# A graph layer with routed experts on one core: buffer fills issued by SyncE, reordered VectorE steps, and unread TensorE products

### What is the reference?

```python
def step(acc, params):                       # over the 8 experts
    w1, bb1, w2, bb2, we = params
    h = gelu(xf @ w1 + bb1)                  # 128 -> 256
    return acc + we[:, None] * (h @ w2 + bb2), None

# graph layer: 128 graphs of 128 nodes, 128 features
n = layernorm(x)
msg = einsum('bij,biu->bju', adj, n @ W_msg) / degree    # 0 where the degree is 0
x = x + relu(n @ W_upd + msg + bias)
# mixture of experts: every token takes its best 2 of 8
xf = layernorm(x)
probs = softmax(xf @ gate_w + gate_b)
cw = probs kept at the top 2, 0 elsewhere
x = x + scan of step over (W1, b1, W2, b2, cw.T)
```

### Which lines change?

Five edits. The first layer norm's groups of 1 and 3 tiles become groups of 1, 1 and 2, with the weights centred one step later. Tile 0 is projected on TensorE before tile 1 is transposed, and ScalarE copies tile 0's projection before tile 1's transpose. VectorE's steps of one pass are put in another order: row statistics go between the degree steps, routing steps go between other work, some of them ahead of the graph output. All 28 zero fills are issued by SyncE, four ahead of the first rows, four behind the first four tiles' rows, and then one in each tile of stage two (before: 4 by SyncE, 8 by ScalarE, 16 by GpSimd, all between the stages). TensorE multiplies the identity by itself, 14 times before the first weights are needed and 18 times after the last scatter; nothing reads these products.

```diff
@@ -37,7 +37,7 @@
 W1_ROW = 2 * H + HC
 
 
-NORM_GROUPS = [1, 3] + 7 * [4]
+NORM_GROUPS = [1, 1, 2] + 7 * [4]
 ROUTE_GROUPS = [1, 1, 2] + 5 * [4] + 4 * [2]
 SIZES = sorted(set(ROUTE_GROUPS))
 MOST = 4 * G
@@ -56,8 +56,7 @@
 SHARES = {1: [27], 2: [18, 27], 3: [9, 18, 27], 4: [9, 18, 27, 27]}
 
 
-SP_FILLS = 4
-ACT_FILLS = 12
+FILL_AHEAD = 4
 
 ROWS_AHEAD = 3
 ROWS_RING = 8
@@ -390,10 +389,6 @@
             at = NP * sum(G * m + 1 for m in SIZES if m < n)
             return goes_on[:, at:at + NP * (G * n + 1)]
 
-        def fill(engine, at, p):
-            engine.dma_start(scratch[bass.ds(at, SLOTS)].rearrange("(q s) c -> q (s c)", s=SUB), zeros[:])\
-                  .then_inc(filled[p], 16)
-
         @block.sync
         def _(sp):
             def load_x(k):
@@ -433,12 +428,16 @@
             for k in range(TILES - X_RING + ADJ_RING, TILES):
                 load_adj(k)
 
+            def fill(p):
+
+                if p < NP:
+                    at = sp.value_load(fill_row[0:1, p:p + 1], min_val=0, max_val=NP * REGION - SLOTS)
+                    sp.dma_start(scratch[bass.ds(at, SLOTS)].rearrange("(q s) c -> q (s c)", s=SUB), zeros[:])\
+                      .then_inc(filled[p], 16)
 
             sp.wait_ge(fill_ready, 1)
-            _, at = nc.values_load_multi_w_load_instructions(
-                fill_row[0:1, 0:SP_FILLS], engines=[mybir.EngineType.SP], min_val=0, max_val=NP * REGION - SLOTS)
-            for p in range(SP_FILLS):
-                fill(sp, at[p], p)
+            for p in range(FILL_AHEAD):
+                fill(p)
 
             planned = {}
 
@@ -471,10 +470,13 @@
             sp.wait_ge(scattered, 16 * GRAPHS)
             for t in range(W1_RING):
                 load_rows(t)
+            for t in range(W1_RING):
+                fill(t + FILL_AHEAD)
             for t in range(W1_RING, PTILES):
                 read_plan(t)
                 load_rows(t)
                 load_w1(t)
+                fill(t + FILL_AHEAD)
 
             for i in range(OUT_RING):
                 sp.wait_ge(out_stored[i], 32 * len(range(i, PTILES, OUT_RING)))
@@ -552,14 +554,6 @@
                                                 None, bounds_check=NP * REGION - 1, oob_is_err=False)\
                             .then_inc(scattered, 16)
 
-            pool.wait_ge(fill_ready, 1)
-            for first_p in range(ACT_FILLS, NP, 8):
-                _, at = nc.values_load_multi_w_load_instructions(
-                    fill_row[0:1, first_p:first_p + 8], engines=[mybir.EngineType.Pool],
-                    min_val=0, max_val=NP * REGION - SLOTS)
-                for i in range(8):
-                    fill(pool, at[i], first_p + i)
-
             for t in range(PTILES):
                 pool.wait_ge(result_ready, t + 1)
                 for s in range(SUB):
@@ -631,12 +625,15 @@
 
             for k in range(-STATS_AHEAD, TILES + 1):
                 powers_of = takes_powers(k)
+                if k == -1:
+                    keep_h(0, 0)
+                    keep_h(0, 1)
                 if inside(k + 2) and k + 2 > 0:
                     keep_xt1(k + 2)
                 if powers_of is not None and not TAKES_LATE[powers_of]:
                     take_powers(powers_of)
                     take_second_power(powers_of)
-                if inside(k + 1):
+                if inside(k + 1) and k >= 0:
                     keep_h(k + 1, 0)
                     keep_h(k + 1, 1)
                 if inside(k):
@@ -648,8 +645,8 @@
                 if norm_ends(k) is not None:
                     first_guess(norm_ends(k))
                 if k == -STATS_AHEAD:
-
                     normalise(0)
+                if k == 1 - STATS_AHEAD:
                     keep_xt1(0)
                 if ends(ROUTE_GROUPS, k) is not None:
                     second_guess(ends(ROUTE_GROUPS, k))
@@ -661,14 +658,6 @@
                     nc.scalar.activation(w1_block[:, :, 0:H], w1_raw[:], ACT.Copy).then_inc(w1_hi_ready, 1)
 
             nc.scalar.preload_act_table_set("gelu_and_others")
-            act.wait_ge(fill_ready, 1)
-            act.wait_ge(plan_consts, 1)
-            _, at = nc.values_load_multi_w_load_instructions(
-                fill_row[0:1, SP_FILLS:ACT_FILLS], engines=[mybir.EngineType.Activation],
-                min_val=0, max_val=NP * REGION - SLOTS)
-            for p in range(SP_FILLS, ACT_FILLS):
-                fill(act, at[p - SP_FILLS], p)
-
             def round_xt(t):
                 act.wait_ge(xt_done, t + 1)
                 wait(act, hid_done, 2 * (t - 1))
@@ -964,52 +953,57 @@
                             route(routed, step)
                             step += 1
 
+                def routes_early(count):
+
+                    if second_dev is None:
+                        routes(count)
+
                 degrees(k, 1)
+                row_statistics(early, 0)
+                degrees(k, 2)
+                row_statistics(early, 1)
+                degrees(k, 3)
                 first_norm(norm_dev, 6)
-                degrees(k, 2)
-                first_norm(norm_dev, 7)
-                degrees(k, 3)
-                row_statistics(early, 0)
+                second_norm(second_dev, 6)
+                routes_early(1)
                 if inside(k):
                     mean_messages(k)
-                first_norm(norm_dev, 8)
-                row_statistics(early, 1)
+                first_norm(norm_dev, 7)
+                second_norm(second_dev, 7)
+                routes_early(1)
                 if inside(k):
                     graph_output(k)
+                first_norm(norm_dev, 8)
+                second_norm(second_dev, 8)
+                row_statistics(early, 2)
                 first_norm(norm_dev, 9)
-                second_norm(second_dev, 6)
-                row_statistics(early, 2)
+                second_norm(second_dev, 9)
+                routes_early(1)
+                output_statistics(k, 0)
                 first_norm(norm_dev, 10)
-                second_norm(second_dev, 7)
-                row_statistics(early, 3)
-                second_norm(second_dev, 8)
-                row_statistics(late, 0)
-                row_statistics(late, 1)
-                output_statistics(k, 0)
-                second_norm(second_dev, 9)
-                row_statistics(late, 2)
-                row_statistics(late, 3)
+                routes(1)
                 output_statistics(k, 1)
                 routes(1)
+                row_statistics(early, 3)
+                routes(1)
+                for g in range(G):
+                    row_statistics(late, g)
+                output_statistics(k, 2)
+                routes(1)
                 first_norm(norm, 1)
-                routes(1)
                 first_norm(norm, 2)
                 first_norm(norm, 3)
-                routes(1)
-                output_statistics(k, 2)
+                output_statistics(k, 3)
                 routes(1)
                 first_norm(norm, 4)
-                output_statistics(k, 3)
-                routes(1)
-                first_norm(norm, 5)
-                routes(1)
                 second_norm(second, 1)
                 second_norm(second, 2)
                 second_norm(second, 3)
+                first_norm(norm, 5)
                 second_norm(second, 4)
                 routes(1)
                 second_norm(second, 5)
-                if k == 1 - STATS_AHEAD:
+                if k == 2 - STATS_AHEAD:
                     centre_weights()
                 routes(ROUTE)
 
@@ -1154,7 +1148,10 @@
 
         @block.tensor
         def _(pe):
+
             pe.wait_ge(consts_ready, 1)
+            for _ in range(14):
+                nc.tensor.matmul(ps_gate[:, 0:P], ident[:], ident[:], start=True, stop=True)
             pe.wait_ge(w_in, 3 * 16)
             nc.tensor.matmul(ps_place[:, 0:2 * P + E], mean_of[:], w_all[:], start=True, stop=True).then_inc(mean_done, 1)
 
@@ -1217,9 +1214,12 @@
                                  skip_group_check=True).then_inc(place_done, 1)
 
             for k in range(-STATS_AHEAD, TILES + 1):
+
+                if k == -1:
+                    project(0)
                 if inside(k + 2):
                     turn_xn1(k + 2)
-                if inside(k + 1):
+                if inside(k + 1) and k >= 0:
                     project(k + 1)
                 if inside(k):
                     turn_x2(k)
@@ -1274,6 +1274,10 @@
 
             pe.wait_ge(plan_ready, 6)
             pe.wait_ge(w2_in, 3 * 16)
+
+            pe.wait_ge(scattered, 16 * GRAPHS)
+            for _ in range(18):
+                nc.tensor.matmul(ps_y[1][:, 0, 0], ident[:], ident[:], start=True, stop=True)
             word = None
             for t in range(-2, PTILES):
                 if 0 <= t + 2 < PTILES:
```

### What does the profiler show before the change?

One profiled execution on the slowest core, in us unless ns is written; L12 is line 12 of the kernel. 1 busy time (PEld: TensorE's weight loads), 2 busy tenths in 40 slices (PEclk: granted clock), 3 DMA queues, 4 the chain that ended last, 5 costly groups with the idle time before them and its releaser, 6 DMA issues.

```text
span 609.1 us, 15623 instructions
## 1 busy us (share of the span) xinstructions
PE 505.0 (83%) x3810; PEld 467.5 (77%) x3810; DVE 514.0 (84%) x2176; ACT 332.1 (55%) x812; POOL 331.7 (54%) x375
## 2 busy tenths in 40 slices
PE   1858888888888884108999999999999999999992
PEld 0647666677666673008999999999999999999992
DVE  5599889989998888606988999989889989998982
ACT  4757476777775652004555555555555555555550
POOL 3024142755767777473555555555555565555554
PEclk9988799999997886557999999999999999999997
DMA  7944833444311111596776777787777787777720
GB/s 225 238 122 135 265 105 91 147 121 134 115 42 49 56 51 54 147 256 187 222 224 198 221 212 218 240 235 234 218 214 238 222 235 221 210 213 231 202 81 1
DMA packets 92200, 104.00 MB, mean 171 GB/s; under 512 B 14035, under 2 KB 63469, under 8 KB 92112
## 3 DMA queue, kind: packets, MB, share of 16 engines
q1 hardware_dynamic: 79168, 80.27, 46.4%
q0 software_dynamic: 11216, 21.44, 10.7%
q10 hardware_dynamic: 1728, 1.29, 0.9%
HBM read 79.90 MB, written 26.56 MB: 175 GB/s over the span
## 4 chain that ended last, share of the span: by engine, by line
DVE 64%; issue 14%; PE 9%; DVEq 4%; DMA 2%; POOL 2%; ACT 2%; POOLq 1%; ACTq 0%; SPq 0%
DVE xn L1102 8%; DVE with_low L1110 8%; DVE plus_low L1130 8%; DVE with_both L1115 7%; DVE xt_lo L1094 5%; DVE pre L775 5%; PE ps_h L1175 4%; DVE st L792 3%; DVE st L712 2%; DVE result L1135 2%; DVEq L1115 2%; DVE pay_early L783 2%; ACT xn L583 1%; POOL scratch L551 1%; DVEq L1110 1%
## 5 line engine op out<-in xcount | busy, mean ns | idle before, releaser
L566 POOL DMA_INDIRECT out<-result,out_at x182 | 183.3, 1007 | 142.4 <-DVE result L1135 112.2
L1271 PE MATMUL ps_y<-w_all,gel 128*128 x1456 | 177.0, 275 | 0.0
L1271 PEld LDWEIGHTS ps_y<-w_all,gel 128*128 128x128 f32 x1456 | 170.0, 192 | 0.0
L682 ACT ACTIVATE gel<-ps_hid,w_s 128x256 f32<-128x256 f32 x364 | 143.0, 475 | 32.4 <-PE ps_hid L1262 31.4
L551 POOL DMA_INDIRECT scratch<-pay_early,rows_at x80 | 82.0, 1025 | 105.7 <-issue 54.9
L675 ACT ACTIVATE xt_hi<-ps_xt 128x256 fp32r<-128x256 f32 x91 | 35.0, 385 | 139.7 <-PE ps_xt L1248 136.2
L1260 PE MATMUL ps_hid<-xt_hi,w_s 128*128 128x256 f32 x364 | 110.6, 304 | 0.0
L1261 PE MATMUL ps_hid<-xt_lo,w_s 128*128 128x256 f32 x364 | 102.9, 283 | 0.0
L1262 PE MATMUL ps_hid<-xt_hi,w_s 128*128 128x256 f32 x364 | 102.7, 282 | 0.0
L1115 DVE SCALAR_TENSOR_TENSOR with_both<-b_rows,pay_c,with_low 128x128 f32<-128x128 f32 x182 | 56.0, 349 | 25.9 <-DVE with_low L1110 25.9
L1175 PE MATMUL ps_h<-w_c,xt 128*128 128x256 f32 x256 | 71.8, 431 | 0.0
(11 more groups left out here) (169 smaller groups left out, 716.6 us busy)
## 6 DMA issues: line engine op xcount, KB each, us to landing
w_s<-w_dram SPq DMA_DIRECT2D x182, 257.0 KB
pay_c<-scratch SPq DMA_DIRECT2D x91, 133.0 KB
xs<-in_x SPq DMA_DIRECT2D x32, 256.0 KB, 3.5
adjs<-in_adj SPq DMA_DIRECT2D x32, 256.0 KB, 3.9
out<-result,out_at POOLq DMA_INDIRECT x182
scratch<-zeros POOLq DMA_DIRECT2D x16, 133.0 KB, 4.8
w_dram<-w_block POOLq DMA_DIRECT2D x1, 2056.0 KB, 9.3
scratch<-pay_early,rows_at POOLq DMA_INDIRECT x80
```

What stands on the lines that cost most here:

```text
L566: pool.indirect_dma_start(out_rows, bass.IndirectOffsetOnAxis(out_at[:, t % OUT_RING, s:s + 1], 0), result[:, t % OUT_RING, s], None, boun ...
L682: last = nc.scalar.activation(gel[:, t % 2, HC * i + c], ps_hid[:, t % 2, i, c], ACT.Gelu, bias=bias[:, c:c + 1])
L1271: last = nc.tensor.matmul(ps_y[t % 2][:, s, i], gel[:, t % 2, HC * i + c, s * P:s * P + P], w2_all[:, c, bass.ds(e * P, P)], start=c == 0, ...
```

### How fast was the old version?

| | before |
|---|---|
| median of 3 runs | 610.99 us (609.18 to 612.07) |
| the profiled execution's own time | 610.77 us |
| span in its profile | 609.1 us |
| mean granted TensorE clock | 0.927 |
| busy: PE, DVE, ACT, POOL | 505.0, 514.0, 332.1, 331.7 us |
| DVE busy in 100 to 150 us, in 150 to 200 us | 47.23, 46.83 of 50 us |
| PE busy in 340 to 600 us (DMA share) | 257.03 of 260 us (0.72) |
| granted clock at 240 to 280 us, 280 to 290 us, from 290 us | 0.50, 0.93, 1.00 |

### Did it help?

The kernel now needs 2.7% more time.

| | before | after |
|---|---|---|
| median | 611.45 us (609.18 to 612.07, 4 runs) | 627.41 us (624.54 to 629.87, 4 runs) |
| ratio to before | 1 | 1.0266 (95%: 1.0213 to 1.0319) |
| span of the profiled execution | 609.1 us | 622.7 us |
| mean granted TensorE clock | 0.927 | 0.942 |
| first reads of rows | 270.20 us | 261.15 us |

What follows compares the result with a forecast made beforehand. Stage one was taken as bound by VectorE, stage two by TensorE, with both waiting at the first tiles and the handover. Sum: 611 - 4.5 - 7 - 5.5 = 594 us, range 580 to 607 us.

Steps and rivals of the forecast that it cites:

- The fills in stage two: Stage two: the 24 zero fills moved there meet a DMA share of 0.72 and prefetched tiles, counted as zero.
- The first tiles: Start of stage one: tile 0's projection can start about 4 to 5 us sooner, counted as 4.5 us off.
- The order of VectorE's steps: Stage one: separating dependent degree and routing steps saves at most 20 us in all, counted as 7 us.
- The handover: Between the stages: four fills there save 4 us from the scatters and 1.5 us from the rows.
- The unread products: Handover: may hold TensorE a little past the first rows, but give back its slow clock of 5 us: zero.
- The strongest way to slower: Stage one: routing steps ahead of the graph output delay aggregations, 25 us over 32 tiles, 626 us; slower by over 0.5%: 0.09.

### Why was the prediction wrong?

The forecast was 594 us; 627.41 us was measured. The main cause is that moving the zero fills into stage two on SyncE made SyncE's instruction stream the slowest thing there. Putting only the fills back as they were brought the changed kernel to 607.22 us; moving only the fills in the kernel before took it to 626.21 us.

- **The fills in stage two were counted as zero, because the DMA engines were at a share of 0.72 and tiles are fetched ahead. This step failed, by about 22 us.** It asked whether the DMA engines had room, and not whether the engine that issues the transfers had. SyncE reads a tile's plan, issues its rows and two weight loads, and did that every 3.45 us on average, without a wait, where TensorE took 3.50 us a tile: almost nothing was left. One more address read and one more issue, 1.1 us, made it 4.36 us in its quickest tiles and 4.82 us on average; the 20 fills take 22.8 us of SyncE's time in the trace. Tiles fetched ahead cover a late transfer, but not a slower rate that lasts 20 tiles. With the same fills issued by ScalarE in the same tiles, the kernel took 605.46 us; with SyncE merely reading the addresses as well, 618.76 us. So the reads alone make 11 to 13 us of the loss; the rest goes with the issue of the fill, and what its place in SyncE's queue adds was not measured by itself. The Trainium skill, "DMA: Bandwidth & Descriptors", section "Issuing engines are not separate DMA queues", says that issuing from several engines only saves the sequencer's time for it, which it calls usually small relative to the DMA itself. Here that time, 1.1 us with the address read, is about half of the 2.5 us that a fill takes from issue to landing (median of 28), and it decides 22 us. The same page's section "Latency and other measured facts" gives a `tensor_load` a floor of about 600 ns. The trace does not show that floor: the TENSOR_LOAD records of a fill's address last 0.28 us (median of 28), and the read takes 0.58 us (median) only with the steps that follow it.
- **The first tiles were to win 4.5 us, by projecting tile 0 ahead of tile 1's transpose.** Right in its mechanism and a little large: the projection began at 11.36 instead of 16.19 us, but took 3.53 instead of 3.09 us, and tile 0's degrees came at 17.98 instead of 21.23 us, 3.25 us sooner.
- **The order of VectorE's steps was to win 7 us, by putting other work between steps that need each other. No gain shows.** The forecast's bound used 0.11 us a step, where its own rows give 0.26 - 0.08 = 0.18 us; the 7 us was a choice below either bound. From tile 0's degrees to the row of fill addresses at the end of stage one it was 226.7 us before and 224.2 us in the kernel with only the fills moved, which has the old order; in five kernels with the new order it was 224.1 to 229.3 us. At least some of the gaps between dependent steps became waits for ScalarE. VectorE's waits in stage one before (24 to 242 us):

```profile
DVE deg_max L762 <- PE ps_agg L1190: 3.7, 5, 1.4
DVE half L738 <- ACT guess L613: 3.5, 3, 1.5
```

and after (21 to 236 us):

```profile
DVE half L808 <- ACT guess L614: 8.2, 10, 1.4
DVE total L902 <- ACT powers L619: 6.1, 4, 2.0
DVE half L727 <- ACT guess L607: 1.5, 2, 1.0
DVE deg_max L751 <- PE ps_agg L1187: 0.5, 2, 0.3
```

  Here deg_max waits for the aggregation; the other rows wait for ScalarE. Named waits are 7.2 us before and 16.3 us after: the second layer norm and the routing now ask for ScalarE's exponentials sooner than these are done.
- **The handover was to win 5.5 us, with four fills between the stages instead of 28.** From the row of fill addresses to the first normalisation of rows it took 26.52 us before (247.92 to 274.44 us) and 21.20 us after (242.27 to 263.47 us): 5.3 us, near the forecast. With only the fills moved it took 23.40 us (245.64 to 269.04 us), 3.1 us less than before, so how much of the 5.3 us the fills give is not settled.
- **The unread products were counted as zero.** That fits what was measured: with the fills as before, 607.22 us with them and 608.22 us without, ranges overlapping. At the changed handover no run prices them alone. There they hold TensorE 2.5 us longer behind the first rows and give it the full clock when it starts; from the first normalisation to TensorE's first product with the second weights it took 8.61 us, against 7.94 us with only the fills moved and no unread products, so no gain shows.
- **Without the failed step 594 us would still have been too low.** With the late fills issued by ScalarE the changed kernel took 605.46 us, 5 us below the kernel before, where the other terms had added up to 17 us.
- **The strongest way to slower named 626 us**, near what was measured, but for another reason: routing steps ahead of the graph output that would delay the next aggregation. VectorE waited 0.5 us for aggregations after the first tiles, 3.7 us before, so that did not happen.

### What carries over to other kernels?

Before a transfer is moved to another engine, add up what that engine's sequencer does in one round (reads of addresses, issues, waits) and hold it against the round's length; a sequencer can be full while every busy time on the page and the DMA share look fine. SyncE's work counts as busy nowhere on the page, so its slack is read from its own waits and the average spacing of its issues. The quickest rounds alone mislead: here they took 3.2 us, the average without a wait 3.45 us, against TensorE's 3.50 us. An address that is known early and read late in the loop can cost its issuer more than the issue of the transfer, here 0.64 us on average against 0.36 us: read it on an engine that has time, as ScalarE had here, busy 56 of 100 us.

### What did the runs show of the hardware?

- Reading one address from SBUF into a register took 0.64 us of SyncE's time on average over 20 tiles where nothing used it (0.56 us in the quickest), against the 0.36 us of issuing the 133 KB fill. The load's own record is 0.28 us of that (median of 20).
- The DMA engines carried the fills' traffic in stage two without loss: with ScalarE issuing the fills, they were at 0.85 and 244 GB/s from 280 to 380 us, and TensorE was still busy 99.76 of 100 us.
- The first 28 passes of unread products kept TensorE busy from 1.74 to 6.56 us, and tile 0's transposes then took 0.66 us instead of 1.11 us. TensorE was then busy for 1.17 of the 4.8 us from 6.5 to 11.3 us, and the granted clock was 0.54 from 11.3 to 15 us, for the most part its lower level of 1.2 GHz: tile 0's projection took 3.53 us, where later ones at a clock of 1.00 took 1.89 us. The clock row alone does not tell this in the first microseconds: in the kernel before it shows 1.00 from 15 to 19 us, and the same projection took 3.09 us there.
